# Four graph layers on one core: match-and-replace in a top-56 sort, squares moved to ScalarE, a subtraction folded into weights

### Which function is being tuned?

```python
h = relu(layernorm(x)); x = x + L0(h)   # Chebyshev, 4 orders: T0=h, T1=adj@h, Tk=2*adj@T(k-1)-T(k-2); out=sum Tk@theta[k]
h = relu(layernorm(x)); x = x + L1(h)   # GCN: relu(D^-1/2 (adj+I) D^-1/2 @ (h@kernel))
h = relu(layernorm(x)); x = x + L2(h)   # attention: softmax(beta*cos(h,h) + mask(cos<0) + 10*adj) @ h
h = relu(layernorm(x)); x = x + L3(h)   # e_k = exp(-10*(adj-0.1k)**2), k<150
                                        # w = ssp(ssp(e@W1+b1)@W2+b2); out = sum_j h[:,None,:]*w
# layernorm(x) = (x-mean)/sqrt(var+1e-5);  ssp(v) = softplus(v) - log(2)
```

### What does the change do?

1. The removal step uses the match-and-replace instruction: it takes the eight values found and replaces one match of each by 0.0, where a comparison with the eighth value and a multiplication stood. A memset of one column stands ahead of the four.
2. The squares of the four layer normalisations' passes and of the norms are activations (Square) on ScalarE instead of multiplications on GpSimd.
3. In the Chebyshev recurrence, `theta1 - 3*theta3` stands as the weight of order 1, so that the subtraction `ps_a - b3x2` on VectorE becomes a plain copy on ScalarE.
4. The node steps stand in other slots.

```diff
-PE_AT = {"adjT": 3, "hT0": 8, "cheb3": 10, "cheb2": 13, "h2T_mm": 13, "cheb1": 14, "nT_mm": 15, "delta": 16,
-    "cheb0": 16, "D_mm": 17, "rank_mm": 19, "dots": 19, "rank_parts0": 21, "rank_parts1": 24, "sT_mm": 25, "hT1": 27,
-    "pT_mm": 28, "sperm": 29, "att_mm": 29, "permT": 30, "hw": 33, "gcn_mm": 35}
+PE_AT = {"adjT": 5, "delta": 7, "hT0": 8, "cheb3": 10, "h2T_mm": 10, "rank_mm": 11, "cheb2": 12, "nT_mm": 12,
+    "cheb1": 17, "D_mm": 17, "cheb0": 18, "dots": 18, "rank_parts0": 18, "rank_parts1": 21, "sT_mm": 22, "hT1": 24,
+    "sperm": 24, "pT_mm": 25, "att_mm": 27, "permT": 28, "hw": 28, "gcn_mm": 35}
...
-DVE_AT = {"counts": 0, "lnA1": 1, "lnB1": 2, "ln_var_A1": 3, "ln_var_B1": 3, "ln_out_A1": 4, "split_parts": 4,
-    "max0": 6, "remove0": 7, "ln_out_B1": 7, "max1": 10, "norms": 10, "degrees": 11, "remove1": 14, "cheb_d1": 15,
-    "max2": 15, "remove2": 16, "count_adj": 16, "ranks": 17, "cheb_x1": 17, "max3": 18, "perms": 19, "cosines": 19,
...
+DVE_AT = {"lnA1": 0, "lnB1": 0, "counts": 1, "ln_var_A1": 2, "count_adj": 2, "ln_var_B1": 3, "ln_out_A1": 4,
+    "split_parts": 4, "ln_out_B1": 6, "ranks": 6, "max0": 8, "norms": 8, "remove0": 10, "max1": 13, "remove1": 14,
+    "max2": 16, "remove2": 16, "max3": 17, "perms": 17, "remove3": 18, "cheb_x1": 19, "degrees": 20, "cosines": 20,
...
-POOL_AT = {"ln_square_A1": 0, "ln_square_B1": 0, "ln_power_A1": 1, "ln_power_B1": 1, "norm_square": 5,
-    "norm_power": 5, "degree_power": 6, "count_diag": 7, "norm_rows": 8, "close_sums": 13, "ln_square_A2": 15,
-    "ln_power_A2": 20, "degree_scale": 21, "count_sum": 25, "ln_square_B2": 28, "ln_power_B2": 28}
+POOL_AT = {"ln_power_A1": 0, "ln_power_B1": 0, "norm_power": 0, "count_diag": 0, "norm_rows": 7, "close_sums": 11,
+    "degree_power": 13, "ln_power_A2": 20, "degree_scale": 29, "count_sum": 29, "ln_power_B2": 32}
...
-            def ln_square(ln, v, a, o):
-                pool.wait_ge(ln["xc"], v)
-                pool.tensor_tensor(o[:, :, :], a[:, :, :], a[:, :, :], ALU.mult).then_inc(ln["sq"], 1)
...
-            def norm_square(T, k, p):
-                pool.wait_ge(h2_done, T + 1)
-                pool.tensor_tensor(sq2[:, :, :], h2[:, :, :], h2[:, :, :], ALU.mult).then_inc(nsq_done, 1)
...
+            def ln_square(ln, v, a, o):
+                act.wait_ge(ln["xc"], v)
+                act.activation(o[:, :, :], a[:, :, :], ACT.Square).then_inc(ln["sq"], 1)
+
+            def norm_square(T, k, p):
+                act.wait_ge(h2_done, T + 1)
+                act.activation(sq2[:, :, :], h2[:, :, :], ACT.Square).then_inc(nsq_done, 1)
...
+            def copy_d1(T, k, p):
+                act.wait_ge(g1_pe, T + 1)
+                act.copy(d1[:, :, :].rearrange("n g f -> n (g f)"), ps_a[:, 0:256]).then_inc(g1_done, 1)
...
             def sort_remove(T, k, p, r):
                 dve.wait_ge(sort_step, SORT_STEPS * T + 2 * r + 1)
+                dve.memset(gate[:, :], 0.0)
                 for g in range(G):
-                    v = (srt_w if r else adj_t[p])[:, g, :]
-                    m = dve.scalar_tensor_tensor(out=srt_w[:, g, :], in0=v, scalar=srt[:, g, 8 * r + 7:8 * r + 8], in1=v,
-                                                 op0=ALU.is_lt, op1=ALU.mult)
+                    m = dve.match_replace(srt_w[:, g, :], srt[:, g, 8 * r:8 * r + 8], (srt_w if r else adj_t[p])[:, g, :], 0.0)
                 m.then_inc(sort_step, 1)
...
-            def cheb_d1(T, k, p):
-                dve.wait_ge(g1_pe, T + 1)
-                dve.wait_ge(g3_done, T + 1)
-                dve.tensor_tensor(d1[:, :, :], ps_a[:, 0:256].rearrange("n (g f) -> n g f", g=G), b3x2[:, :, 0:F],
-                                  ALU.subtract).then_inc(g1_done, 1)
...
-                m = dve.tensor_tensor(th[r, 0:2, r], thin[r, 0:2, :], thin[r, 2:4, :], ALU.subtract)
+                dve.tensor_tensor(th[r, 0, r], thin[r, 0, :], thin[r, 2, :], ALU.subtract)
+                m = dve.scalar_tensor_tensor(out=th[r, 1, r], in0=thin[r, 3, :], scalar=-3.0, in1=thin[r, 1, :],
+                                             op0=ALU.mult, op1=ALU.add)
```

More of the change, by code:

```diff
@@ L68 @@
 NC16 = 640 + 128 * SG
-PE_AT = {"adjT": 3, "hT0": 8, "cheb3": 10, "cheb2": 13, "h2T_mm": 13, "cheb1": 14, "nT_mm": 15, "delta": 16,
-    "cheb0": 16, "D_mm": 17, "rank_mm": 19, "dots": 19, "rank_parts0": 21, "rank_parts1": 24, "sT_mm": 25, "hT1": 27,
-    "pT_mm": 28, "sperm": 29, "att_mm": 29, "permT": 30, "hw": 33, "gcn_mm": 35}
-ACT_AT = {"copy_adjT": 6, "copy_hT0": 11, "twice_b3": 12, "twice_b2": 15, "copy_h2T": 15, "copy_nT": 18, "log21": 19,
-    "log_D": 20, "recip_D": 21, "copy_ranked0": 24, "copy_ranked1": 27, "exp_logits": 28, "log20": 28, "copy_sR": 29,
-    "copy_pT": 30, "copy_hT1": 30, "copy_permT": 35}
-DVE_AT = {"counts": 0, "lnA1": 1, "lnB1": 2, "ln_var_A1": 3, "ln_var_B1": 3, "ln_out_A1": 4, "split_parts": 4,
[3 rows of a table removed]
-    "combine": 26, "remove5": 26, "attend": 30, "gcn_y": 31, "ln_var_B2": 31, "check_ranked": 31, "max6": 34,
-    "gcn_x2": 35, "ln_out_B2": 35}
-POOL_AT = {"ln_square_A1": 0, "ln_square_B1": 0, "ln_power_A1": 1, "ln_power_B1": 1, "norm_square": 5,
-    "norm_power": 5, "degree_power": 6, "count_diag": 7, "norm_rows": 8, "close_sums": 13, "ln_square_A2": 15,
-    "ln_power_A2": 20, "degree_scale": 21, "count_sum": 25, "ln_square_B2": 28, "ln_power_B2": 28}
+PE_AT = {"adjT": 5, "delta": 7, "hT0": 8, "cheb3": 10, "h2T_mm": 10, "rank_mm": 11, "cheb2": 12, "nT_mm": 12,
+    "cheb1": 17, "D_mm": 17, "cheb0": 18, "dots": 18, "rank_parts0": 18, "rank_parts1": 21, "sT_mm": 22, "hT1": 24,
+    "sperm": 24, "pT_mm": 25, "att_mm": 27, "permT": 28, "hw": 28, "gcn_mm": 35}
+ACT_AT = {"ln_square_A1": 7, "ln_square_B1": 7, "copy_adjT": 9, "copy_hT0": 11, "norm_square": 12, "twice_b3": 14,
[3 rows of a table added]
+DVE_AT = {"lnA1": 0, "lnB1": 0, "counts": 1, "ln_var_A1": 2, "count_adj": 2, "ln_var_B1": 3, "ln_out_A1": 4,
[5 rows of a table added]
+POOL_AT = {"ln_power_A1": 0, "ln_power_B1": 0, "norm_power": 0, "count_diag": 0, "norm_rows": 7, "close_sums": 11,
+    "degree_power": 13, "ln_power_A2": 20, "degree_scale": 29, "count_sum": 29, "ln_power_B2": 32}
 def tables():
@@ L601, in _ @@
             count_diag(*t0)
-            ln_square(lnA, 1, xc, sq)
             ln_power(lnA, 1, var, rstd)
@@ L605, in _ @@
             degree_power(*t0)
-            ln_square(lnA, 2, xc, sq)
             ln_power(lnA, 2, var, rstd)
@@ L624, in steps @@
                         at("count_diag", count_diag, *n)
-                        at("ln_square_A1", ln_square, lnA, 2 * t + 3, xc, sq)
                         at("ln_power_A1", ln_power, lnA, 2 * t + 3, var, rstd)
-                        at("ln_square_A2", ln_square, lnA, 2 * t + 4, xc, sq)
                         at("degree_power", degree_power, *n)
@@ L633, in steps @@
                         at("close_sums", close_sums, *b)
-                    at("ln_square_B1", ln_square, lnB, 2 * t + 1, xc2, sq2)
                     at("ln_power_B1", ln_power, lnB, 2 * t + 1, var2, rstd2)
-                    at("norm_square", norm_square, *c)
                     at("norm_power", norm_power, *c)
                     at("norm_rows", norm_rows, *c)
-                    at("ln_square_B2", ln_square, lnB, 2 * t + 2, xc2, sq2)
                     at("ln_power_B2", ln_power, lnB, 2 * t + 2, var2, rstd2)
@@ L756, in _ @@
             copy_adjT(*t0)
+            ln_square(lnA, 1, xc, sq)
             act.activation(setup[:, 0:1], c32s[:, C_BIAS:C_BIAS + 1], ACT.Exp).then_inc(setup_act, 1)
@@ L773, in _ @@
             twice_b2(*t0)
+            copy_d1(*t0)
             rbf(0, 0, 0)
             rbf(0, 0, 1)
+            ln_square(lnA, 2, xc, sq)
             copy_hT(0, 1)
@@ L796, in steps @@
                         at("twice_b2", twice_b2, *n)
+                        at("copy_d1", copy_d1, *n)
                         at("copy_hT1", copy_hT, n[0], 1)
+                        at("ln_square_A1", ln_square, lnA, 2 * t + 3, xc, sq)
+                        at("ln_square_A2", ln_square, lnA, 2 * t + 4, xc, sq)
                     if not first:
@@ L802, in steps @@
                         at("copy_permT", copy_permT, *n)
+                    at("ln_square_B1", ln_square, lnB, 2 * t + 1, xc2, sq2)
+                    at("norm_square", norm_square, *c)
+                    at("ln_square_B2", ln_square, lnB, 2 * t + 2, xc2, sq2)
                     at("copy_h2T", copy_h2T, *c)
@@ L1435, in _ @@
                 sort_round(*of(0, 1), r)
-            cheb_d1(*t0)
             cheb_x1(*t0)
@@ L1468, in steps @@
                         at("check_ranked", check_ranked, *n)
-                        at("cheb_d1", cheb_d1, *n)
                         at("cheb_x1", cheb_x1, *n)
```

### Where does the old version spend its time?

The page is one execution under the profiler, slowest core; times in us unless marked ns, Lnnn a source line. Parts: engine busy times, 40 slices in busy tenths (PEclk is TensorE's granted clock), DMA queues, the critical chain, the costliest instruction groups (busy, mean ns, idle before and its releaser), DMA issues.

```text
span 1529.1 us, 33204 instructions
## 1 busy us (share of the span) xinstructions
PE 1307.5 (86%) x10223; PEld 687.4 (45%) x10223; DVE 1394.1 (91%) x4066; ACT 1230.3 (80%) x1703; POOL 869.4 (57%) x1173
## 2 busy tenths in 40 slices
PE   3888888888888898988888988888888889888884
PEld 2544444444444444544444544444444445444442
DVE  7799999989999899998989999899898998989964
ACT  1598888888878888887888878888788977878994
POOL 1355665755556655556655656655566554666564
PEclk9999999999989999998999999999899998999997
DMA  2001000111000111000100000101000000000000
GB/s 55 18 26 29 12 22 26 29 29 28 12 19 25 28 28 28 4 28 25 28 28 28 4 24 28 28 28 28 4 24 28 28 28 4 24 28 28 18 12 14
DMA packets 78709, 35.59 MB, mean 23 GB/s; under 512 B 37392, under 2 KB 78352, under 8 KB 78608
## 3 DMA queue, kind: packets, MB, share of 16 engines
q1 hardware_dynamic: 78608, 34.59, 8.1%
HBM read 21.99 MB, written 12.58 MB: 23 GB/s over the span
## 4 chain that ended last, share of the span: by engine, by line
DVE 53%; PE 20%; issue 13%; ACT 8%; POOL 4%; DVEq 1%; ACTq 0%; POOLq 0%
DVE srt_w L1190 12%; DVE pair L1368 9%; DVE srt L1183 6%; PE ps_v L900 5%; PE ps_v L889 4%; DVE pair L1370 4%; POOL sq L514 3%; DVE ln_sum L1257 3%; PE ps_a L926 2%; ACT wbuf L678 2%; DVE perm L1252 2%; DVE h L1268 2%; ACT hbuf L673 2%; PE ps_a L936 2%; DVE xc L1259 2%
## 5 line engine op out<-in xcount | busy, mean ns | idle before, releaser
L668 ACT ACTIVATE sbuf<-ps_v,b1c 128x1024 f32<-128x1024 f32 x288 | 326.2, 1133 | 59.8 <-PE ps_v L889 59.8
L889 PE MATMUL ps_v<-ebuf,w1z 64*128 64x512 f32 x1152 | 366.3, 700 | 0.2
L900 PE MATMUL ps_v<-hbuf,w2bd 64*64 64x512 f32 x2304 | 338.8, 660 | 30.3 <-ACT wbuf L678 30.3
L673 ACT ACTIVATE hbuf<-sbuf 128x1024 f32<-128x1024 f32 x288 | 312.3, 1084 | 0.0
L678 ACT ACTIVATE wbuf<-ps_v 128x1024 f32<-128x1024 f32 x288 | 303.5, 1054 | 4.8 <-DVE pair L1368 3.2
L1368 DVE SCALAR_TENSOR_TENSOR pair<-wbuf,einv,pair 128x512 f32<-128x512 f32 x384 | 287.9, 750 | 3.9 <-ACT wbuf L678 3.4
L1190 DVE SCALAR_TENSOR_TENSOR srt_w<-srt_w,srt 128x128 f32<-128x128 f32 x640 | 282.1, 502 | 0.4
L514 POOL TENSOR_TENSOR sq<-xc 128x256 f32<-128x256 f32 x128 | 123.9, 968 | 148.4 <-DVE xc L1259 148.2
L518 POOL TENSOR_TENSOR var<-var,eps 128x4 f32<-128x4 f32 x128 | 51.0, 398 | 269.3 <-DVE var L1264 269.3
L879 PEld LDWEIGHTS ps_arg<-ranked,c16s 128*128 128x128 f16 x1792 | 86.7, 102 | 242.4 <-issue 170.1
L664 ACT ACTIVATE ebuf<-ps_arg 128x512 f32<-128x512 f32 x288 | 177.5, 616 | 6.3 <-PE ps_arg L879 6.3
(11 more groups left out here) (193 smaller groups left out, 2459.1 us busy)
## 6 DMA issues: line engine op xcount, KB each, us to landing
adj_t<-in_adj SPq DMA_DIRECT2D x32, 256.0 KB, 2.9
adj_c<-in_adj SPq DMA_DIRECT2D x32, 256.0 KB, 3.4
x_t<-in_x SPq DMA_DIRECT2D x32, 128.0 KB, 3.0
x_h<-x SPq DMA_DIRECT2D x32, 128.0 KB, 1.7
x_h<-h SPq DMA_DIRECT2D x32, 128.0 KB, 1.8
out<-ofin SPq DMA_DIRECT2D x32, 128.0 KB, 2.0
c32s<-in_table SPq DMA_DIRECT2D x1, 387.0 KB, 5.5
c16s<-in_table SPq DMA_DIRECT2D x1, 384.0 KB, 4.3
```

The source lines that it names most:

```text
L668: act.activation(sbuf1[q][:, :], ps_v1[:, :], ACT.Exp, bias=b1c[:, 0:1]).then_inc(s1_done, 1)
L673: act.activation(hbuf[q][:, :], sbuf1[q][:, :], ACT.Ln, bias=1.0).then_inc(h_done, 1)
L889: m = pe.matmul(ps_v1[:, 512 * i:512 * i + 512], w1z[k, i, :], e_of(u)[k, :], start=True, stop=True)
L900: m = pe.matmul(ps_v2[o, 512 * e:512 * e + 512], w2bd[k, k], hbuf[q][k, 512 * i:512 * i + 512], start=True, stop=True)
```

### How long did it take before?

| | |
|---|---|
| time, median of 3 runs | 1532.03 us (1530.54 to 1534.24) |
| profiled execution, its own time | 1530.85 us |
| its span | 1529.1 us, 33204 instructions |
| PE busy | 1307.5 us (86%), x10223 |
| DVE busy | 1394.1 us (91%), x4066 |
| ACT busy | 1230.3 us (80%), x1703 |
| POOL busy | 869.4 us (57%), x1173 |
| chain that ended last | DVE 53%, PE 20%, issue 13%, ACT 8%, POOL 4% |
| mean granted TensorE clock | 0.929 |

### What happened to the run time?

Faster: a run takes 7.0% less time than it did.

| | before | after |
|---|---|---|
| time, median | 1531.28 us (4 runs) | 1422.49 us (4 runs, 1420.73 to 1424.13) |
| ratio | | 0.9296, 95% interval 0.9261 to 0.9332 |
| profiled execution, its span | 1529.1 us | 1420.5 us |
| mean granted TensorE clock | 0.929 | 0.960 |

What follows compares the result with a forecast made beforehand. The prediction took VectorE to bound the steady state, shedding about 75 us, of which some 2 us per tile would be realised: 32 x 2 = 64 us, 1532 - 64 = 1468 us, range 1422 to 1515.

Steps and rivals of the forecast that it cites:

- VectorE bounds the steady state: Steady state: VectorE busy 93.94 of 100 us, against 87.17 for the matmuls and 80.36 for ScalarE.
- The long removals are GpSimd's doing: Removal step, 768 times: about 107 us is waiting inside the instruction, coinciding with GpSimd work on two SBUF inputs.
- What VectorE sheds, forecast at about 75 us: VectorE's busy time: removals some 75 us less, lost subtraction 11 us less, added memsets at most 10 us more.
- the price of the new removal: Match-and-replace on VectorE: about 0.3 us of engine time with its value load, against 0.41 for the old form.
- GpSimd disturbs VectorE less without the squares: GpSimd loses 160 squares of near 1 us each and so disturbs VectorE less; no separate saving given.
- ScalarE has room for the squares and the copy: ScalarE takes five squares and a copy per tile, 192 x 0.3 = 58 us, to 84% of the old span.
- its link in the chain: A square's share of the dependency chain shrinks from 1.05 to 0.4 us when moved to ScalarE.
- Only some 2 us per tile count: VectorE, TensorE and ScalarE come within a few per cent, TensorE's clock may fall; 32 x 2 = 64 us realised.
- The way to the other side: Value load and replacement cost 0.5 us together, VectorE gains 69 us, squares queue: about 1580 us; slower given 0.11.

### Why was the prediction right?

The main cause of the measured 109 us: the old removal reads two tensors from SBUF and was held while GpSimd read wide operands, and match-and-replace is not. With match-and-replace alone the kernel took 1468.66 us (ratio 0.9582, 0.9555 to 0.961), 64 of the 109 us; with everything but match-and-replace it took 1525.08 us, 0.9942 of the kernel before. The rest came with the new order and the squares on ScalarE together, on top of match-and-replace: squares and copy in the old order gave 1461.58 us, and the new order then 1422.49 us.

The mechanism was right and several sizes were not. The forecast was 1468 us, 64 us less, and 109 came. That the measured 1422.49 us lies in the range of 1422 to 1515 by half a microsecond is luck. That the forecast equals the 1468.66 us of match-and-replace alone is chance too: it counted the other parts in.

**VectorE bounds the steady state: right, but its busy time alone does not give the time.** It was busy 1394.1 of 1529.1 us. It lost 103 us, and the time fell by 109; with match-and-replace alone it lost 70, and the time fell by 64. But with everything except match-and-replace it lost 31 us, and the time fell by 8.

**The long removals are GpSimd's doing: right, and shown.** When GpSimd's additions of `close_sums` were cut to 4 columns each, with the old removal untouched, the groups that had taken 3.75 us for four took 1.13 us, and the in-place removals' busy time fell from 282.1 to 220.8 us. The trace of the kernel before shows how. Two removals of the group of 3.75 us, one by one, and the GpSimd additions beside them (start us, us):

```profile
715.19 0.87 DVE L1190 SCALAR_TENSOR_TENSOR srt_w<-srt_w,srt 128x128 f32<-128x128 f32 x1
715.98 0.88 DVE L1190 SCALAR_TENSOR_TENSOR srt_w<-srt_w,srt 128x128 f32<-128x128 f32 x1
```

```profile
715.19 0.72 POOL L591 TENSOR_TENSOR sT<-lq 128x256 f32<-128x256 f32 x1
715.99 0.73 POOL L593 TENSOR_TENSOR sT<-sT,kmat 128x256 f32<-128x256 f32 x1
```

The additions end at 715.91 and 716.72, the removals at 716.06 and 716.86, some 0.15 us later each time. So it is everywhere: 640 of the 768 removals took at most 0.36 us, and each of the 128 longer ones ended 0.14 to 0.16 us after the end of a GpSimd operation that reads 160 to 512 columns. No short removal lies inside such an operation. The Trainium skill, in "SBUF — State Buffer", section "Summary: rules for kernel authors", says that of a VectorE operation with two SBUF inputs and a GpSimd operation that reads SBUF, the second to issue "fully blocks" until the first finishes; on wide operations the trace agrees, as a removal is not slowed but ends just after the other does. But not every GpSimd operation holds the removal. The kernel before, GpSimd and VectorE at the same moment:

```profile
731.13 1.02 POOL L520 TENSOR_TENSOR rstd<-var,expo 128x4 f32<-128x4 f32 x1
```

```profile
730.91 1.14 DVE L1190 SCALAR_TENSOR_TENSOR srt_w<-srt_w,srt 128x128 f32<-128x128 f32 x4
```

A power on 4 columns takes 1.02 us, and the four removals beside it took 1.14 us, the undisturbed time. In the whole trace 157 short removals lie from start to end inside such powers. Here the measurement decides: what counted was how wide GpSimd's operation reads, not how long it lasts. All 157 are powers; a long operation of another kind on few columns is not in these kernels. The same Trainium skill, in "VectorE: DVE Perf Modes", section "Two Vector instructions with no wait between them", gives the value load and the replacement as two instructions with one input each; the trace after has them as such, 80 and 274 ns. One tensor input is not enough in general, though: `perm` (a tensor in SBUF and one number per partition) took 244 ns at least and up to 1260 ns in the changed kernel beside GpSimd's additions, and the comparison `nz`, with one tensor input, had a median of 730 ns before, half of the time behind a GpSimd product, and of 265 ns in the new order.

**What VectorE sheds, forecast at about 75 us: too small, 103 measured.** Two things made it small. First, the sum itself: 0.41 us for the old removal less 0.3 for the new one, over 768 removals, is 84 to 87 us and not the 75 that was carried on. Second, the mis-sized term, the price of the new removal: 0.3 us with its value load, plus up to 10 us of memsets, was taken; four with loads and memset took 1.04 us, 0.26 each. An undisturbed old group took 1.05 us to the next start as well (of its 1.13 us, 0.08 overlap the next instruction, so the 0.41 was 0.02 too high), so nearly the whole stretch of 101 us (318 us busy, against 192 groups of 1.13) was saved. The subtraction is 13.4 us of busy time fewer, where 11 were counted. Steps elsewhere then shifted, which the sum left out: `h` of the last normalisation fell from 30.3 to 13.9 us and the comparison `nz` from 17.1 to 8.5, while the pair steps rose by 22.5 and 10.8 us and `perm` by 3.6.

**"GpSimd disturbs VectorE less without the squares": not so where it was meant.** GpSimd's busy time fell from 869.4 to 693.4 us, yet the pair steps' mean rose from 750 to 808 ns, and in the changed kernel with the old removal the removals were still stretched by 84 us. None of the 128 long removals of the kernel before ended behind a square; the wide sums and products held them.

**ScalarE has room for the squares and the copy: right.** Forecast 58 us and 84% of the old span; its busy time rose by 33 us, to 1263.3, 83% of it, and by 59 us with the same steps in the old order. One square took 0.49 or 0.53 us on average, where 0.3 was taken for its cost and 0.4 for its link in the chain, and GpSimd had taken 0.97 and 1.02. But they gave little: 7 us on top of match-and-replace in the old order. Where they stand in ScalarE's order weighs more: with the squares one or two slots earlier, so that ScalarE waited 97.7 us for their input, the kernel took 1565.43 us instead of 1461.58.

**Only some 2 us per tile count, as the three engines come close together and the clock may fall: wrong in the clock.** The mean granted clock rose from 0.929 to 0.960, and TensorE's busy time fell from 1307.5 to 1266.2 us. In the trace the clock drops to 0.50, 1.2 GHz, behind stretches in which TensorE stood for want of VectorE (0.67 of 2 us busy, then 0.50). Fewer such gaps gave clock back: 217 us at 1.2 GHz before, 114 after, 85 with match-and-replace alone, and 292 with all but match-and-replace. The wait that went away is that of the matmul behind VectorE's step `later`, which stands right behind a held group of removals: 30.2 us in 28 times before, 3.4 us once with match-and-replace alone. The Trainium skill, in "TensorE: Matmul & The Clock Gate", section "What's actually happening", has 1.2 GHz as the state of an idle array and 2.4 GHz as that of a busy one; by that rule, fewer gaps give clock back here, and the runs agree. In all 109 us were realised, 3.4 us for each of 32 tiles, where 2 were counted; how much of the difference is the clock's, no run separates.

**The way to the other side, 0.5 us for value load and replacement together: did not come.** The two take 0.26 us from one start to the next.

What stays open: how the 39 us between the two kernels with match-and-replace and squares (1461.58 and 1422.49 us) divide. VectorE's busy time differs by 23 us (1314.4 and 1291.3), mostly `h` and `nz`; the remaining 16 us are time in which VectorE stood. `h` and `nz` were as short (13.9 and 8.5 or 8.6 us) in both other kernels with the new order, so their gain comes with the order; but those kernels took 1525.08 and 1550.74 us, so it does not decide the time. The time at the low clock went the other way (50 us and 114 us). No run moved `h` and `nz` alone, so this part is read from traces and not shown. What the folded subtraction is worth by itself was not measured either. The new order with the squares on GpSimd was measured only with slots chosen by hand (1550.74 us).

### What carries over to other kernels?

When the mean of an instruction lies far above its minimum and median, look at what GpSimd reads at those moments: another VectorE form can give all of the difference back, here 64 us of 1532, though it costs as much as the old one when undisturbed. Whether a form escapes is seen in its longest instance: MAX8 and match-and-replace never took over 303 ns, while `perm`, with one tensor input, reached 1260. VectorE time in front of a matmul costs more than itself where TensorE then stands and comes back at 1.2 GHz. A step moved to another in-order engine needs its slot chosen anew: moving three squares by one or two slots was worth 104 us here.

### What did the hardware show that was not expected?

- A two-input VectorE operation that meets a wide GpSimd operation is held until that one ends: all 128 long removals ended 0.14 to 0.16 us behind it. Four took 3.75 us instead of 1.13, each held by one addition.
- How wide GpSimd reads decides, not how long it lasts or over how many partitions: a power of 1.02 us on 4 columns held nothing, while `nTm`, 512 columns on 4 partitions, held 18 removals in the kernel with narrow sums.
- The stretch moves on in part: with match-and-replace alone, `pair`, `perm` and `xc` took 13, 10 and 7 us more, of about 101 us saved.
- A kernel with more idle time on VectorE can have the higher clock: 0.983 at 1461.58 us and 0.960 at 1422.49 us. The mean clock alone does not rank kernels.
